# Gamma and beta of a layer applied to transposed rows by ScalarE, with node products and low halves moved to GpSimd, in a four-layer graph network

**Profile.** One profiled execution on the slowest core, in us unless ns is written; L12 is line 12 of the kernel. 1 busy time (PEld: TensorE's weight loads), 2 busy tenths in 40 slices (PEclk: granted clock), 3 DMA queues, 4 the chain that ended last, 5 costly groups with the idle time before them and its releaser, 6 DMA issues.

```text
span 251.6 us, 3930 instructions; the slowest of 8 cores (249.9 to 251.6 us)
## 1 busy us (share of the span) xinstructions
PE 241.6 (96%) x1514; PEld 217.9 (87%) x1514; DVE 163.1 (65%) x419; ACT 81.9 (33%) x172; POOL 28.7 (11%) x38
## 2 busy tenths in 40 slices
PE   8999999999999999949999999999999999999992
PEld 7689999889999988839899999978889888898892
DVE  2648998889998898897761697985045211153454
ACT  4659303346323511234531050112057122330000
POOL 0000000000000000112442200527400000000120
PEclk9999999999999999997999999999999999999998
DMA  6899999800112000000000000000000000000112
GB/s 137 306 290 314 284 330 333 274 24 3 44 39 87 0 3 0 0 0 0 3 1 3 0 0 3 0 3 0 0 0 3 0 0 1 4 0 0 44 43 83
DMA packets 9555, 16.71 MB, mean 66 GB/s; under 512 B 960, under 2 KB 4416, under 8 KB 9536
## 3 DMA queue, kind: packets, MB, share of 16 engines
q1 hardware_dynamic: 9536, 16.46, 21.0%
HBM read 15.41 MB, written 1.05 MB: 65 GB/s over the span
## 4 chain that ended last, share of the span: by engine, by line
PE 88%; DVE 6%; DMA 2%; ACT 2%; issue 1%; SPq 0%; DVEq 0%
PE banks L457 57%; PE banks L748 4%; PE banks L602 3%; PE banks L515 3%; PE banks L514 3%; PE banks L601 3%; PE banks L516 3%; PE banks L680 3%; PE banks L749 2%; DMA W_raw<-weights_dram 2%; PE banks L540 2%; PE banks L546 1%; PE banks L543 1%; DVE W_hi L1217 1%; PE banks L655 1%; DVE stats L1005 1%
## 5 line engine op out<-in xcount | busy, mean ns | idle before, releaser
L457 PE MATMUL banks<-A_hi,slab 128*128 128x512 f32 x128 | 40.0, 391 | 0.0
L457 PEld LDWEIGHTS banks<-A_hi,slab 128*128 128x128 f32 x128 | 24.0, 188 | 5.4 <-DVE slab L951 0.3
L457 PE MATMUL banks<-A_lo,slab 128*128 128x512 f32 x64 | 25.0, 390 | 0.0
L778 ACT ACTIVATE std<-mv,eps 128x2 f32<-128x2 f32 (+2 forms) x24 | 7.1, 296 | 52.3 <-DVE mv L1015 52.3
L951 DVE TENSOR_TENSOR slab<-ytmp,slab 128x512 fp32r<-128x512 f32 x8 | 5.5, 692 | 23.2 <-ACT slab L933 23.2
L1435 POOL TENSOR_SCALAR xres<-ytmp,negm,rstd 128x256 f32<-128x256 f32 x14 | 10.7, 772 | 85.3 <-DVE rstd L1030 85.3
L1435 POOL TENSOR_SCALAR stage<-stage,negm,rstd 128x512 f32<-128x512 f32 x8 | 6.5, 807 | 121.1 <-DVE rstd L1030 121.1
L515 PE MATMUL banks<-P_lo,A_hi 128*128 128x256 f32 x64 | 18.1, 283 | 0.0
L514 PE MATMUL banks<-P_hi,A_hi 128*128 128x258 f32 x64 | 18.0, 282 | 0.0
L516 PE MATMUL banks<-P_hi,A_lo 128*128 128x258 f32 x64 | 18.0, 282 | 0.0
L951 DVE TENSOR_TENSOR slab<-banks,slab 128x512 fp32r<-128x512 f32 x12 | 8.3, 692 | 13.7 <-ACT slab L757 13.7
(11 more groups left out here) (163 smaller groups left out, 673.0 us busy)
## 6 DMA issues: line engine op xcount, KB each, us to landing
A_raw<-adjT_dram SPq DMA_DIRECT2D x16, 256.0 KB, 9.1
slab_raw<-adj_dram SPq DMA_DIRECT2D x8, 512.0 KB, 15.4
W_raw<-weights_dram SPq DMA_DIRECT2D x10, 256.0 KB, 14.9
xres<-x_dram SPq DMA_DIRECT2D x1, 1024.0 KB, 15.8
xT_raw<-xT_dram SPq DMA_DIRECT2D x3, 256.0 KB, 5.8
out_dram<-xres SPq DMA_DIRECT2D x3, 256.0 KB, 2.7
rows_sb<-rows_dram SPq DMA_DIRECT2D x1, 640.0 KB, 12.3
ytmp<-diag_dram SPq DMA_DIRECT2D x1, 512.0 KB, 10.8
```

Of the source, the lines that this page charges most:

```text
L457: mm = nc.tensor.matmul(o, s, v, start=(start and i == 0), stop=(stop and i == len(passes) - 1), skip_group_check=True)
L778: nc.scalar.activation(std[:, i:i + len(norm[1])], v, ACT.Sqrt, bias=eps[:]).then_inc(std_ready.sem, std_ready.one(norm))
```

**Old kernel.**

- time, median of 3 runs: 255.61 us (255.03 to 256.25)
- the profiled execution: its own time: 253.4 us
- its span on the slowest core: 251.6 us (cores: 249.9 to 251.6)
- busy in the span: TensorE 96%, VectorE 65%, ScalarE 33%, GpSimd 11%
- TensorE busy in 84-94, 94-104 us: 10.00, 10.00 us
- TensorE busy in 104-111, 111-117 us: 5.60 of 7, 3.73 of 6 us
- TensorE busy in 117-134, 134-163 us: all
- granted clock of TensorE: 1.00 of full speed in these stretches, but 0.72 in 111-117 us
- one root on ScalarE; one y copy on ScalarE: 0.30 us; 0.62 us
- one node product with its sum on VectorE (128x1024): 1.22 us
- one low half of 128x512 on GpSimd: 1.37 us

**Task.**

```python
def hypergraph_conv(x, adj, W, b):
    H = (adj != 0).astype(x.dtype)
    w = adj.reshape(N, -1)[:, :C]                      # first row of adj
    xw = jnp.einsum('ncd,hd->nch', x, W)
    Dn = jnp.einsum('nce,ne->nc', H, w)
    Dn = jnp.where(Dn > 0, 1.0 / Dn, 0.0)
    Be = H.sum(axis=1)
    Be = jnp.where(Be > 0, 1.0 / Be, 0.0)
    m = Be[:, :, None] * jnp.einsum('nce,nch->neh', H, xw)
    out = Dn[:, :, None] * jnp.einsum('nce,neh->nch', H, m)
    return out + b

h = jax.nn.relu(hypergraph_conv(x, adj, W1, b1))       # 1024 x 512
h = layer_norm(h, gamma, beta)
y = hypergraph_conv(h, adj, W2, b2)                    # 1024 x 256
return y + x
```

**Modification.** Gamma and beta are no longer folded into W2 and a beta row. The transposed rows in PSUM have the columns of h on partitions, so ScalarE reads each of the four 128x128 blocks with a per-partition scale (gamma) and bias (beta) and writes them to the row tile's slot in SBUF; then it makes the high half from that slot, and VectorE the low half from it. The beta row on TensorE, its operand and its copy are gone. The split of W2 is a plain one, its high half by ScalarE in the second layer's norms and its low half by GpSimd. Of the eight node products the last three are made by GpSimd, and ScalarE sums them. y is split straight from PSUM, its low half by VectorE in place of GpSimd. The order of the first row tiles in VectorE's and ScalarE's queues changes: the low halves of Z's second half come earlier, and ScalarE makes the high halves of Z's second half before the relu of tile 1.

```diff
 WARM_UP = 18
+FIRST_POOL = NT - 3
 HT_SLOTS = 6
...
 W_BETA = [W_L2B, W_L2B + 1]
-W_ORDER = [W_L0, W_L0 + 1, W_L1, W_L2A, W_L2A + 1, *W_BETA, W_L3, W_L3 + 1, W_L3 + 2]
+W_ORDER = [W_L0, W_L0 + 1, W_L1, W_L2A, W_L2A + 1, W_L3, W_L3 + 1, W_L3 + 2]
 T_LAG, Y_LAG = 3, 4
...
     ended += [*U_LABELS[:3], ("L1", 0), ("L1", 1), U_LABELS[3]]
-    job(U_LABELS[4], ("beta", 0), ("L1", 2), ("L1", 3))
+    job(U_LABELS[4])
+    taken.append(None)
+    job(("L1", 2), ("L1", 3))
     job(*(("T", e) for e in range(NT)))
...
         w_hi_done, w_split = sem("w_hi_done"), sem("w_split")
-        const_in, rows_in, const_made, beta_made = (sem(n) for n in ("const_in", "rows_in", "const_made", "beta_made"))
+        const_in, rows_in, const_made = (sem(n) for n in ("const_in", "rows_in", "const_made"))
         x_in, diag_in, diag_added, diag_back, stored = (sem(n) for n in ("x_in", "diag_in", "diag_added", "diag_back", "stored"))
-        wrow_in, dn_made = sem("wrow_in"), sem("dn_made")
+        wrow_in, dn_made, product_made, dn_summed = (sem(n) for n in ("wrow_in", "dn_made", "product_made", "dn_summed"))
+        w_scaled, beta_split = sem("w_scaled"), sem("beta_split")
         xt_first_in, first_hi, first_split = (sem(n) for n in ("xt_first_in", "first_hi", "first_split"))
...
                     mm.then_inc(bank_done.sem, bank_done.one(label))
-
-            def beta_rows():
-
-                label = ("beta", 0)
-                open_bank(label)
-                pe.wait_ge(beta_made, HC)
-                for i in range(2):
-                    pe.wait_ge(w_full[W_L2B + i], 16)
-                    for j in range(2):
-                        mm = nc.tensor.matmul(psum(label)[:, 0:F], beta_cols(2 * i + j), raw_weight(W_L2B + i)[:, F * j:F * (j + 1)],
-                                              start=(i == 0 and j == 0), stop=(i == 1 and j == 1))
-                mm.then_inc(bank_done.sem, bank_done.one(label))
...
             spread_T(U_LABELS[4], Q_hi, Q_lo, lambda m: None)
-            beta_rows()
             for g in (2, 3):
...
                     if e == 0 and n % 2 == 0:
-                        pe.wait_ge(ylo_ready.sem, ylo_ready.at(n // 2))
+                        pe.wait_ge(split_ready.sem, split_ready.at(("y", n // 2)))
                     label = (kind, e // 2)
...
                     if t == 0:
-                        pe.wait_ge(w_split, W_ORDER.index(W_BETA[1]) + 1)
+                        pe.wait_ge(beta_split, len(W_BETA))
                     for j in range(HC):
...
                 utile(i)
-            for i in W_ORDER[W_ORDER.index(W_BETA[0]):]:
+            for i in W_ORDER[W_ORDER.index(W_L3):]:
                 split_weight(i)
...
                 x2(g)
+                if g == 1:
+                    for i in W_BETA:
+                        act.wait_ge(w_full[i], 16)
+                        nc.scalar.copy(W_hi[:, i * HALF:(i + 1) * HALF], raw_weight(i)).then_inc(w_scaled, 1)
                 if g + 1 in PAIRS:
                     root(("x2", (2 * g + 2, 2 * g + 3)))
-                if g == 0:
-                    act.wait_ge(bank_done.sem, bank_done.at(("beta", 0)))
-                    nc.scalar.copy(betaW[:], psum(("beta", 0))[:, 0:F]).then_inc(beta_read.sem, beta_read.one(("beta", 0)))
                 if g == 2:
...
 
+            def sum_product(n):
+                act.wait_ge(product_made, n - FIRST_POOL + 1)
+                nc.scalar.activation(node_product(n), node_product(n), ACT.Identity, accum_out=dn[:, n:n + 1]).then_inc(dn_summed, 1)
+
             edges("T")
...
                 hi_job(("Z", 0, f), fmajor(P_hi, 0, f))
+            sum_product(FIRST_POOL)
             for s in range(STEPS):
-                if s == EARLY_H:
-                    hi_job(("Z", 1, 0), fmajor(P_hi, 1, 0))
-                    root(("h", (1,)))
-                    hi_job(("Z", 1, 1), fmajor(P_hi, 1, 1))
+                if s == 1:
+                    sum_product(FIRST_POOL + 1)
+                    sum_product(FIRST_POOL + 2)
+                    for f in range(FC):
+                        hi_job(("Z", 1, f), fmajor(P_hi, 1, f))
                 t = s - T_LAG
                 if 0 <= t < NT:
-                    hi_job(("hT", t), Q_hi[:, HALF * (t % SLOTS):HALF * (t % SLOTS + 1)])
+                    act.wait_ge(bank_done.sem, bank_done.at(("hT", t)))
+                    for j in range(HC):
+                        c = slice(P * j, P * (j + 1))
+                        ins = nc.scalar.activation(slot(t % SLOTS)[:, c], psum(("hT", t))[:, c], ACT.Identity, bias=cols_sb[:, HC + j:HC + j + 1], scale=cols_sb[:, j:j + 1])
+                    ins.then_inc(ht_scaled.sem, ht_scaled.one(("hT", t)))
+                    act.wait_ge(ht_scaled.sem, ht_scaled.at(("hT", t)))
+                    hi(("hT", t), Q_hi[:, HALF * (t % SLOTS):HALF * (t % SLOTS + 1)], slot(t % SLOTS))
                 if s < NT:
...
                     nc.scalar.activation(slot(s % SLOTS), slot(s % SLOTS), ACT.Relu).then_inc(relu_ready.sem, relu_ready.one(("h", s)))
-                if s == 0:
-                    root(("h", (0,)))
+                if s < EARLY_H:
+                    root(("h", (s,)))
                 if EARLY_H <= s - 1 < NT:
...
                     g = (s - Y_LAG) // 2
-                    act.wait_ge(psum_read.sem, psum_read.at(("y", g)))
-                    hi(("y", g), tiles_of(P_hi, 2 * g, 2), split_tiles(ytmp[:, 2 * F * (g % 2):2 * F * (g % 2 + 1)]))
+                    act.wait_ge(bank_done.sem, bank_done.at(("y", g)))
+                    hi(("y", g), tiles_of(P_hi, 2 * g, 2), split_tiles(psum(("y", g))))
             edges("T2")
...
                 dve.wait_ge(w_hi_done, W_ORDER.index(i) + 1)
-                if i == W_BETA[0]:
-                    dve.wait_ge(bank_done.sem, bank_done.at(("beta", 0)))
-                if i in W_BETA:
-                    for j in range(2):
-                        g, w = 2 * (i - W_L2B) + j, slice(c + F * j, c + F * (j + 1))
-                        ins = nc.vector.scalar_tensor_tensor(out=W_lo[:, w], in0=raw_weight(i)[:, F * j:F * (j + 1)], scalar=cols_sb[:, g:g + 1],
-                                                             in1=W_hi[:, w].bitcast(F32), op0=ALU.mult, op1=ALU.subtract)
-                else:
-                    ins = nc.vector.tensor_tensor(W_lo[:, c:c + HALF], raw_weight(i), W_hi[:, c:c + HALF].bitcast(F32), ALU.subtract)
-                ins.then_inc(w_split, 1)
+                nc.vector.tensor_tensor(W_lo[:, c:c + HALF], raw_weight(i), W_hi[:, c:c + HALF].bitcast(F32), ALU.subtract).then_inc(w_split, 1)
...
                     dve.wait_ge(dn_made, n)
-                if n == 4:
-                    dve.wait_ge(bank_done.sem, bank_done.at(("Z", 0, 1)))
-                junk = stage[:, N:2 * N] if n < 4 else W_hi[:, W_L0 * HALF:W_L0 * HALF + N]
-                nc.vector.scalar_tensor_tensor(out=junk, in0=slab[:, N * n:N * (n + 1)].bitcast(F32), scalar=1.0, in1=ytmp[:],
+                nc.vector.scalar_tensor_tensor(out=stage[:, N:2 * N], in0=slab[:, N * n:N * (n + 1)].bitcast(F32), scalar=1.0, in1=ytmp[:],
                                                op0=ALU.mult, op1=ALU.mult, accum_out=dn[:, n:n + 1]).then_inc(dn_made, 1)
...
                 c = slice(4 * h, 4 * h + 4)
-                dve.wait_ge(dn_made, 4 * h + 4)
+                dve.wait_ge(dn_made, 4 if h == 0 else FIRST_POOL)
+                if h == 1:
+                    dve.wait_ge(dn_summed, NT - FIRST_POOL)
                 link(nc.vector.tensor_scalar(dinv[:, c], dn[:, c], LEAST, None, ALU.max))
...
             node_weight(4)
-            node_weight(5)
-            split_weight(W_BETA[0])
...
 
+            def rows_lo(t):
+                c = slice(HALF * (t % SLOTS), HALF * (t % SLOTS + 1))
+                lo(("hT", t), Q_hi[:, c], Q_lo[:, c], slot(t % SLOTS))
+
             def rows_gather(t):
...
                 if 0 <= s - T_LAG < NT:
-                    t = s - T_LAG
-                    c = slice(HALF * (t % SLOTS), HALF * (t % SLOTS + 1))
-                    lo_job(("hT", t), Q_hi[:, c], Q_lo[:, c])
+                    rows_lo(s - T_LAG)
                 if normed:
...
                     g = (s - Y_LAG) // 2
-                    dve.wait_ge(bank_done.sem, bank_done.at(("y", g)))
-                    dve.wait_ge(beta_read.sem, beta_read.at(("beta", 0)))
-                    if g >= 2:
-                        dve.wait_ge(ylo_ready.sem, ylo_ready.at(g - 2))
-                    nc.vector.tensor_tensor(ytmp[:, 2 * F * (g % 2):2 * F * (g % 2 + 1)].rearrange("p (t c) -> p t c", t=2), psum(("y", g))[:].rearrange("p (t c) -> p t c", t=2),
-                                            betaW[:].unsqueeze(1).to_broadcast([P, 2, F]), ALU.add).then_inc(psum_read.sem, psum_read.one(("y", g)))
+                    lo(("y", g), tiles_of(P_hi, 2 * g, 2), tiles_of(P_lo, 2 * g, 2), split_tiles(psum(("y", g))))
                 if normed:
...
 
+
+            def z_lo(f):
```

(84 more changed lines are left out.)

**Outcome.** The edit cost 1.6% of the run time.

| | before | after |
|---|---|---|
| time, median | 255.32 us (253.28 to 256.25, 4 runs) | 259.10 us (258.69 to 259.88, 4 runs) |
| ratio of the times | | 1.0162 (95% interval 1.0131 to 1.0193) |
| spans of the cores in the profiled execution | 249.9 to 251.6 us | 255.0 to 256.9 us |
| VectorE, ScalarE, GpSimd busy | 65%, 33%, 11% | 63%, 37%, 13% |

What follows compares the result with a forecast made beforehand. TensorE, busy 96% of the span, was taken as the bound. Starting y about 2.2 us earlier, losing about 2.6 us later and gaining nothing from the beta rows was put at +0.5 us: 256.1 us, range 253.0 to 258.6 us.

Steps and rivals of the forecast that it cites:

- products on GpSimd as work taken off VectorE: Ahead of Z's late low half: 5.3 us leaves VectorE, GpSimd products take 2.7 us each; y starts about 2.2 us earlier.
- The prediction's sum: Whole kernel: y starts about 2.2 us earlier, about 2.6 us lost up to the last rows, beta rows swallowed: +0.5 us.
- The rival that was named and got no term: GpSimd and VectorE slow each other, longer ScalarE chain stalls TensorE every step, lowering its clock: about 258.5 us; slower: chance 0.33.
- ScalarE's passes: Per row tile, four passes add 1.4 us; step 3.6 to 3.7 us, 2.5 us lost over six or seven steps.
- The beta rows: On TensorE: 1.5 us of work removed from the path, but swallowed by VectorE's chain ahead of Z.

**Why the prediction was wrong.**

The last y is here TensorE's first matmul of the eighth and last tile of y, counted from its first of row tile 0, in the median of the eight cores; a ratio is one to the kernel before.

**The main cause, shown.** I forecast 256.1 us, near no change, within 253.0 to 258.6 us; the kernel took 259.1 us, a ratio of 1.0162; the last y came 5.4 us later (46.5 against 41.1). Two causes of about the same size made it slower. The first: GpSimd's three node products (2.4 us each, one after another) held VectorE for 5.4 us. Three VectorE instructions that took 0.16, 0.16 and 1.23 us before took 1.45, 2.12 and 3.39 us; the first two ended with a GpSimd product, and the third 1.1 us after one, its own length. With the products cut from 1,024 to 8 columns the three were back at their lengths, the last y came 3.5 us earlier and the ratio was 1.0042; with the three products put back on VectorE it came 2.4 us earlier and the ratio was 1.0106. The second: four ScalarE passes for gamma and beta on each row tile. Without them the last y came 3.1 us earlier and the ratio was 1.0047. With the passes gone and the products back on VectorE the ratio was 0.9933, faster than before.

**The step that failed: products on GpSimd as work taken off VectorE.** The prediction's sum subtracted 5.3 us of weight work from VectorE's queue, three node products among it, and let GpSimd run beside it at 2.7 us per product, so that y would start about 2.2 us earlier. GpSimd's time was close (2.41 us). What the sum did not have is that the two engines don't run side by side on such operands. Counted from row tile 0's first product, row tile 4 started 2.4 us later than before and the first y 2.0 us later. A run in which GpSimd did the same products but began only once VectorE had done its two-operand SBUF instructions was faster, last y 1.6 us earlier, although the products ended 2.8 us later. So of the 3.5 us at least 1.6 are the blocking; the other 1.9 are GpSimd's pace, part of it owed to that later start. With the products cut, the first y came 1.5 us earlier than before: without GpSimd's product time that step of the sum would have held in direction and roughly in size. The sum was also loose in itself: it took 2.2 us where the text ahead of it had found 1 to 2 us, and 2.6 less 2.2 is 0.4, not 0.5.

The page "SBUF — State Buffer" of the Trainium skill, section "Who interferes with whom", states this as a rule: a pair of SBUF ports is shared by VectorE and GpSimd as an exclusive lock, held for the whole instruction. A VectorE instruction needs it when it has two SBUF inputs and GpSimd's instruction reads SBUF, or when it runs in a two-port mode, and not when one input comes from PSUM. The trace agrees. The instruction with `dn` and `dinv` and the one with `slab` and `ytmp` both stood (2.12 and 3.39 us), while two low halves with one input in PSUM took 1.29 us, as without GpSimd. By that rule a node product issued at 100.72 us can't start before GpSimd's third ends at 103.03 us; it ended at 104.11. The third instruction that stood (1.45 us) has one SBUF input; that it ran in a two-port mode is not shown by the trace.

**The rival that was named and got no term.** The prediction gave, as the way to the other side, that GpSimd and VectorE slow each other and the ScalarE chain stalls TensorE in every step and lowers its clock, about 258.5 us. In the main that is what happened, and by a little more. There was a row for it in the trace of the kernel before: a node product on VectorE that took 1.62 us in place of 1.22 us and ended 1.07 us after a GpSimd norm, which itself took 1.08 us in place of 0.77 us. The sum gave it no term.

```profile
102.43 1.08 POOL L1435 TENSOR_SCALAR stage<-stage,negm,rstd 128x512 f32<-128x512 f32 x1 [101.99 <-DVE rstd L1030]
102.96 1.62 DVE L1217 SCALAR_TENSOR_TENSOR W_hi<-slab,ytmp 128x1024 fp32r<-128x1024 f32 x1
```

**ScalarE's passes: right mechanism, size a little low.** I put four passes at 1.4 us, ScalarE's step at 3.6 to 3.7 us and the loss up to the last rows at 2.6 us. They took 1.50 us, and taking them away gave 3.1 us, both with the products on GpSimd (46.51 to 43.42) and with them on VectorE (44.14 to 41.07). ScalarE's steps, from one group of passes to the next, were 3.2 to 3.8 us behind the first one. But the loss did not spread as 0.4 us over each step. By the run without the passes, 1.1 us of it was there at the first y, 0.8 us came up to the y of tile 3, and 1.2 us fell in the single step to tile 4, where TensorE has no more row tiles to make and its steps become short. In that step TensorE needed 1.93 us before and 3.28 us after on the slowest cores. By "ScalarE: Activation LUTs" of the Trainium skill, section "What ACT_TABLE_LOAD costs", a pass with two pointer operands is 186 ns plus two times 93 ns plus 0.833 ns per column, and neighbours overlap by 93 ns, an estimate of 1.64 us for four. The trace has 1.50 us, a little less.

**The beta rows: swallowed only in part.** I held that their 1.5 us on TensorE would be swallowed, because VectorE's queue ahead of Z sets the time. Taken out of the kernel before alone, they brought a ratio of 0.9970 (0.9947 to 0.9993), and in the timeline 0.3 us of 1.54 us up to row tile 0. TensorE waited instead: in the changed kernel 0.50 us for a low half right where the rows had been, and 0.41 us for the norms of the second layer. So not all was swallowed, and the place was the second layer's queue, not Z.

**What stays open.** With both causes taken away the kernel was 1.7 us faster than before (ratio 0.9933). In the profiled executions 0.3 us of it lies ahead of row tile 0 and 1.4 us in the last y of the latest core, where the kernel before had a lowered clock on three of eight cores (0.59 to 0.63 in 113-117 us) and this one on none; whether the other executions divide alike is not shown. What the low halves of W2 and the y split do by themselves, moved to GpSimd and back to VectorE, was not separated; no wait in the trace points to them.

**What to carry to other kernels.**

Before elementwise work goes from VectorE to GpSimd, list what VectorE runs meanwhile. Here two instructions with two SBUF inputs and one with a single one stood until GpSimd's ended, and those that read PSUM did not; one of only four columns took 2.12 us in place of 0.16. And when a pass is put on an engine that is a third busy on average, price it in the step where the bound engine's own work is shortest: ScalarE was 33% busy here, and with 1.5 us more per tile TensorE stood 1.04 us in that one step for the low half made behind it.

**What the runs showed of the hardware that I had not expected.**

- The blocked instructions did not stand less for being small: two of four columns took 1.45 and 2.12 us. Between them a RECIPROCAL of four columns, one SBUF input, took its 0.18 us inside a GpSimd product, and so did statistics of 512 columns (0.69 us) and an instruction with one input in PSUM and one in SBUF (0.75 us) in the run where GpSimd started later.
- It works the other way too. With the products on VectorE, GpSimd's norm of 512 columns took 1.59 us in place of 0.77 us: it was issued at 102.49 us, behind a VectorE product that ended at 103.4 us. And with GpSimd's products cut to 8 columns, one of them took 1.19 us in place of 0.20, beside a VectorE product.

```profile
102.23 1.21 DVE L1182 SCALAR_TENSOR_TENSOR W_hi<-slab,ytmp 128x1024 fp32r<-128x1024 f32 x1
...
102.49 1.59 POOL L1403 TENSOR_SCALAR stage<-stage,negm,rstd 128x512 f32<-128x512 f32 x1 [14.39 <-DVE rstd L1006]
...
97.29 1.23 DVE L1182 SCALAR_TENSOR_TENSOR stage<-slab,ytmp 128x1024 f32<-128x1024 f32 x1
...
97.39 1.19 POOL L1423 TENSOR_TENSOR W_hi_raw<-slab,ytmp 128x8 f32<-128x8 f32 x1
```

- A lowered clock came with the longer wait of TensorE. After 3.39 us of idling, the granted clock of the changed kernel's slowest core was 0.50 of full speed from 113 to 117 us, the 1.2 GHz level; it was 0.50 to 0.78 on all eight cores, while before only three were below 1.00 there (windows of the slowest core: window, then length and busy us of each engine, then clock). Row tile 4 took 2.70 us (112.30 to 115.00) where the kernel before needed 1.47 us.

```profile
113.00:117.00 4.00, 3.65 (x13) 2.68 (x12) 2.05 (x5) 2.55 (x6) 0.16 (x1) 0.50 0.00 0
117.00:134.00 17.00, 15.16 (x100) 13.29 (x100) 12.51 (x32) 14.96 (x37) 3.85 (x5) 0.97 0.00 1
```
